# A two-layer decoder on eight cores: some 790 engine calls in a new order, and sigmoids computed as tanh

## The chip, the cores and the metric

The kernel runs on the 8 cores of one Trainium2 chip. Each core takes two of the sixteen sequences (T = 256 tokens of width 256) and holds every weight it needs, and no core waits for another. The metric is the device time of the slowest core in microseconds. Before the change it is 240.74 us, the median of 3 runs (239.0 to 247.97).

## The reference

`x` is (16, 128, 256). Each of six sublayers adds its result to `x`, after a layer norm of its input:

```
x = x + recurrence(layernorm(x))             # L0_attn:  gated linear recurrence
x = x + cross_attention(layernorm(x), ctx)   # L0_xattn: 16 heads of 128
x = x + ffn_fp8(layernorm(x))                # L0_ffn:   gelu gate, hidden 1024, fp8 rounding
x = x + retention(layernorm(x))              # L1_attn:  ternary weights, 16 heads of 16
x = x + gqa(layernorm(x), ctx)               # L1_xattn: 16 query heads, 4 key heads, RoPE, 256 keys
x = x + moe(layernorm(x))                    # L1_ffn:   16 experts, top 4, one shared
```

The sublayer whose arithmetic the change touches is the recurrence:

```
gate_x = sigmoid(block_diagonal_linear(x, ig_w, ig_b))
gate_a = sigmoid(block_diagonal_linear(x, ag_w, ag_b))
log_a  = -8.0 * gate_a * softplus(a_param)
a, a_square = exp(log_a), exp(2.0 * log_a)
x_in   = x * gate_x * sqrt(1 - a_square)     # the root is 1 at the first token
h[t]   = a[t] * h[t-1] + x_in[t]
```

## The kernel before

It is written instruction by instruction: `engines` holds one list of calls for each of the five queues (SP for transfers, POOL, PE, ACT, DVE), some 790 calls in all, and each call waits on semaphores and issues one to ten instructions. **An engine takes its calls strictly in the order written**, so a call whose inputs are late holds up all that stand behind it on that engine, and the order of the lists is the schedule. There is no planner at run time.

The two sequences (b = 0, 1) go through the six sublayers one after the other, shifted, so that one's attention overlaps the other's feed-forward. Within a sublayer the work is cut into units: 4 of cross attention for each sequence (`Cross`, units u = 0 to 7), 2 halves of the feed-forward, 4 of grouped-query attention for each sequence (`GroupedQuery`, u = 0 to 7), 5 groups of experts for each sequence (`Experts`). A unit of attention passes PE (queries), ACT and DVE (the high and low f16 halves, since most products are made of three f16 ones by `split_product`, L76 to L78), PE (scores), DVE (max), ACT (exp), POOL (probabilities, L613 and L1441), PE (transpose, mix, project), so the engines hand over to one another all the time.

- **PE.** `cross.pe_job(i)`, i = 0 to 15, makes keys and values from the context, and `gqa.pe_job(n)`, n = 0 to 7, those of the second attention. They depend on little and fill PE while a chain through the other engines runs. `norm_transpose` (L296) needs the whole norm of a sequence: `norm_stats` on DVE (L277 to L281), `norm_pow` on POOL (L286), `norm_apply` on DVE (L290). `pe_project` (L660) reads weight WO[n] out of `oss_weights_then_experts`.
- **ACT.** Besides the units' own calls it makes the high half of each weight (`hi`, L257). `act_weight` does that for the experts' weights. The recurrence's functions are Abs, Exp, Ln (`act_softplus`, L348 to L352), Sigmoid (L398), Exp (L407, L411) and Sqrt (L417); the compiler puts an ACT_TABLE_LOAD ahead of the first use of each set.
- **DVE.** The low halves (`lo`, L268), the norms, the rotations of the second attention (`dve_rotate`, L1252 to L1254), the scan (L440) and the additions to `x` (L1707 for the experts, 34 of them).
- **SP.** `load_piece(i)` brings one of 52 weight pieces, most through a ring of six slots. A load into a used slot waits for the split of the piece that lay there (`wait_split`), and all later loads wait behind it. `WK`, `WV`, `WQ`, `WO` belong to cross attention, `FFN_IN` to the feed-forward (its products wait for all six pieces), `GK`, `GV`, `GQ`, `GO` to the second attention, `MOE` to the experts.

The lines that the prediction follows are, for the start, L348 to L440 and `pe_hT` (L446); for cross attention, `pe_project` and `gqa.pe_job(0)`; for the feed-forward, `pe_x`, `pe_side` (L719) and `pe_out` (L780); for the end, `dve_silu`, `dve_product`, `dve_add` (L1648, L1657, L1707) and `moe.store`.

## Time and profile before

| | |
|---|---|
| runs | 240.74, 239.0, 247.97 us |
| the profiled execution | 240.41 us; span of its slowest core 238.3 us |
| spans of the eight cores | 234.3 to 238.3 us |
| busy on the slowest core | PE 210.6, DVE 178.5, ACT 159.3, POOL 93.5 us |
| weight traffic | 26.4 MB read, 112 GB/s over the span |

The execution's own time is 2.1 us more than the span of its slowest core. Busy times overlap, so only one of them can be what the span is made of, and which one must be read stretch by stretch: an engine that is busy for 90% of a stretch may still be waited for by nobody. On the page, a matmul's duration runs past the start of the next one, so PE's busy time is read together with the places at which it had nothing to start.

### The profile page before, as it was taken

How to read it: one execution, taken by the hardware profiler on the slowest of the kernel's cores; microseconds unless marked ns; L12 is line 12 of the kernel's file. 1: busy time of each engine (PE TensorE's matmuls, PEld its weight loads, DVE VectorE, ACT ScalarE, POOL GpSimd, SP SyncE). 2: the span in 40 equal slices, each digit the busy share in tenths (PEclk: the TensorE clock that was granted, in tenths of full speed). 3: DMA queues.
4: the chain of work that ended last, by engine and by line, in shares of the span. 5: the costliest groups of instructions: out<-in, count | busy, mean ns of one | idle time of the engine just before them, and what ended most of it. 6: DMA issues, size and time to landing. Idle time of an engine off the chain costs nothing.

```text
span 238.3 us, 5395 instructions; the slowest of 8 cores (234.3 to 238.3 us)
## 1 busy us (share of the span) xinstructions
PE 210.6 (88%) x1960; PEld 164.7 (69%) x1960; DVE 178.5 (75%) x377; ACT 159.3 (67%) x426; POOL 93.5 (39%) x109
## 2 busy tenths in 40 slices
PE   0598999999989999986499899997999999979981
PEld 0445979779977798743287576664889896669970
DVE  2558998869666869879868868877859975575983
ACT  2897479989889787597558658878958554213320
POOL 5300106513762144307644547966370551101520
PEclk9999999999999999999979999999999999989998
DMA  6999896998003934408002005120800200000000
GB/s 113 306 325 327 231 369 230 261 331 302 3 0 119 265 107 133 157 1 220 3 0 67 3 0 159 42 66 23 235 11 4 65 3 0 3 1 3 22 3 22
DMA packets 8665, 27.02 MB, mean 113 GB/s; under 512 B 1088, under 2 KB 1856, under 8 KB 8512
## 3 DMA queue, kind: packets, MB, share of 16 engines
q1 hardware_dynamic: 8640, 26.68, 36.9%
q8 instruction: 16, 0.26, 0.4%
q14 instruction: 9, 0.07, 0.1%
HBM read 26.42 MB, written 0.26 MB: 112 GB/s over the span
## 4 chain that ended last, share of the span: by engine, by line
PE 58%; DVE 13%; issue 12%; ACT 6%; POOL 6%; DMA 2%; SPq 1%; DVEq 0%; ACTq 0%; POOLq 0%
PE ps L76 9%; PE ps L78 9%; PE ps L77 9%; PE ps L660 6%; PE ps L1474 5%; PE ps L1490 4%; PE ps L520 3%; PE ps L642 3%; DMA columns<-in_columns 2%; DVE keys_and_tables L1412 2%; PE ps L1456 2%; DVE x_residual L1707 1%; POOL oss_keys_values_then_gqa L1441 1%; PE ps L296 1%; DVE x_normed L290 1%
## 5 line engine op out<-in xcount | busy, mean ns | idle before, releaser
L76 PE MATMUL ps<-xT_parts,oss_weights_then_experts 128*128 128x128 f16 x184 | 33.3, 224 | 0.0
L78 PE MATMUL ps<-xT_parts,oss_weights_then_experts 128*128 128x128 f16 x184 | 33.3, 225 | 0.0
L77 PE MATMUL ps<-xT_parts,oss_weights_then_experts 128*128 128x128 f16 x184 | 33.3, 224 | 0.0
L268 DVE SCALAR_TENSOR_TENSOR oss_weights_then_experts<-staging_ring,oss_weights_then_experts 128x768 f16<-128x768 f32 (+1 forms) x23 | 23.9, 1056 | 2.7 <-ACT oss_weights_then_experts L257 2.7
L286 POOL TENSOR_TENSOR small<-small,neghalf 128x1 f32<-128x1 f32 x12 | 6.7, 559 | 45.0 <-DVE small L281 45.0
L1672 POOL TENSOR_TENSOR retention_then_experts<-gqa_weights,retention_then_experts 128x512 f16<-128x512 f32 (+1 forms) x10 | 10.3, 1035 | 33.1 <-ACT retention_then_experts L1666 33.1
L1707 DVE SCALAR_TENSOR_TENSOR x_residual<-ps,retention_then_experts,x_residual 128x256 f32<-128x256 f32 x34 | 16.4, 483 | 8.6 <-PE ps L78 7.1
L257 ACT ACTIVATE oss_weights_then_experts<-staging_ring 128x768 f16<-128x768 f32 (+1 forms) x23 | 21.0, 931 | 2.4 <-PE ps L660 2.4
L1441 POOL TENSOR_TENSOR oss_keys_values_then_gqa<-oss_keys_values_then_gqa,keys_and_tables 128x1024 f32<-128x1024 f32 x8 | 16.4, 2047 | 12.2 <-DVE keys_and_tables L1436 12.2
L1427 ACT ACTIVATE oss_keys_values_then_gqa<-ps,keys_and_tables 128x256 f32<-128x256 f32 x32 | 17.8, 574 | 3.0 <-DVE keys_and_tables L1416 2.7
L613 POOL TENSOR_TENSOR work<-work,small 128x512 f32<-128x512 f32 x8 | 10.0, 1255 | 24.0 <-DVE small L608 24.0
L76 PEld LDWEIGHTS ps<-xT_parts,oss_weights_then_experts 128*128 128x128 f16 x184 | 18.6, 101 | 1.0 <-DVE work L493 0.6
L77 PEld LDWEIGHTS ps<-xT_parts,oss_weights_then_experts 128*128 128x128 f16 x184 | 18.6, 101 | 0.8 <-issue 0.5
L78 PEld LDWEIGHTS ps<-xT_parts,oss_weights_then_experts 128*128 128x128 f16 x184 | 18.5, 101 | 0.0
L660 PE MATMUL ps<-oss_weights_then_experts,work 128*128 128x256 f32 x64 | 15.7, 388 | 0.0
L520 PE MATMUL ps<-gqa_weights,ctxT_raw 128*128 128x512 f32 x32 | 15.5, 619 | 0.0
L1490 PE MATMUL ps<-gqa_weights,oss_keys_values_then_gqa 128*128 128x256 f32 x64 | 15.4, 384 | 0.0
L1474 PE MATMUL ps<-oss_keys_values_then_gqa 128*128 128x512 f32 x32 | 15.4, 603 | 0.0
L1666 ACT CAST retention_then_experts<-gqa_weights 128x512 f16<-128x512 f32 (+1 forms) x10 | 5.6, 558 | 14.2 <-DVE gqa_weights L1657 9.8
L1490 PEld LDWEIGHTS ps<-gqa_weights,oss_keys_values_then_gqa 128*128 128x128 f32 x64 | 11.5, 190 | 1.9 <-ACT oss_keys_values_then_gqa L1482 0.6
L660 PEld LDWEIGHTS ps<-oss_weights_then_experts,work 128*128 128x128 f32 x64 | 11.5, 190 | 1.7 <-ACT work L650 0.2
L1464 ACT COPY oss_keys_values_then_gqa<-ps 128x512 f32<-128x512 f32 x16 | 9.1, 599 | 5.2 <-PE ps L1456 5.2
(258 smaller groups left out, 692.1 us busy)
## 6 DMA issues: line engine op xcount, KB each, us to landing
staging_ring<-in_piece SPq DMA_DIRECT2D x22, 512.0 KB, 9.4
staging_ring<-in_piece SPq DMA_DIRECT2D x17, 384.0 KB, 3.9
gqa_weights<-in_piece SPq DMA_DIRECT2D x8, 512.0 KB, 8.5
oss_weights_then_experts<-in_piece SPq DMA_DIRECT2D x4, 512.0 KB, 10.0
gqa_weights<-in_ret_weights SPq DMA_DIRECT2D x1, 1024.0 KB, 19.0
x_residual<-in_x SPq DMA_DIRECT2D x2, 128.0 KB, 3.1
ctxT_raw<-in_piece SPq DMA_DIRECT2D x1, 256.0 KB, 4.6
out<-x_residual SPq DMA_DIRECT2D x2, 128.0 KB, 1.7
```

Of the source, the lines that this page charges most:

```text
L76: nc.tensor.matmul(out, a[0], b[0], start=start, stop=False, skip_group_check=True)
L77: nc.tensor.matmul(out, a[0], b[1], start=False, stop=False, skip_group_check=True)
L78: return nc.tensor.matmul(out, a[1], b[0], start=False, stop=stop, skip_group_check=True)
L257: self.nc.scalar.activation(self.parts[i][0], self.slot(i), ACT.Copy, scale=WS if i != CTX else 1.0).then_inc(self.s_whi, 1)
L268: self.nc.vector.scalar_tensor_tensor(out=self.parts[i][1], in0=self.slot(i), scalar=WS if i != CTX else 1.0, in1=self.parts[i][0], op0=AL ...
L520: ins = c.nc.tensor.matmul(bank, c.ctx_raw[:, k * T + b * S:k * T + (b + 1) * S], w[:, k, :], start=k == 0, stop=k == KT - 1, skip_group_c ...
L660: ins = c.nc.tensor.matmul(c.bank(self.O_BANK)[:, 0:D], self.mix[:, j * S:(j + 1) * S], w[:, j, :], start=n == 0 and j == 0, stop=n == sel ...
L1427: ins = self.c.nc.scalar.activation(self.probs[u % 2][:, h, :], self.c.bank(self.S_BANK + f)[:, j * KEYS:(j + 1) * KEYS], ACT.Exp, scale=s ...
L1441: self.c.nc.gpsimd.tensor_tensor(p, p, self.rinv.unsqueeze(2).to_broadcast([P, REP, KEYS]), ALU.mult).then_inc(self.s_p, 1)
L1474: ins = self.c.nc.tensor.matmul(self.c.bank(self.C_BANK), self.v[b][:, i, g * HD:(g + 1) * HD], self.pT[:, i, :], start=i == 0, stop=i == ...
L1490: ins = c.nc.tensor.matmul(c.bank(self.O_BANK)[:, 0:D], self.mix[:, h * S:(h + 1) * S], w[:, h, :], start=h == 0, stop=h == REP - 1, skip_ ...
L1707: c.nc.vector.scalar_tensor_tensor(out=c.x[:, b, :], in0=self.down_bank(b, i, p)[:, j * D:(j + 1) * D], scalar=self.combine[:, b, e:e + 1] ...
```

## The change

It does four things.

- The recurrence's sigmoids become tanh, by sigmoid(z) = (1 + tanh(z/2)) / 2. The halves are carried into the biases (a new small DVE instruction makes them), the coefficients of the two exponentials (now also given as bias), the product with `x` (now scalar_tensor_tensor) and the root (scale 0.25 and bias 0.25, so that it is half of what it was).
- The tables of ACT are loaded by hand at four places: one with Exp and Ln at the very start, one with Exp and Tanh after Ln, the one with Sqrt ahead of the root, and the one with Exp and Tanh again right after it. No other function needs another.
- A memset of one column (0.25) is added on POOL.
- All five lists are put in a new order. About 290 of the some 790 calls stand elsewhere. No call is added to or taken from a list. What each call issues is unchanged but for those named above.

The diff, cut to its core (the lists of moved calls are shown only where the prediction speaks of them):

```diff
         self.bn = small.take([P, B, 6], F32)
         self.mv = small.take([P, B, 2], F32)
         self.veps, self.rstd = small.take([P, B], F32), small.take([P, B], F32)
+        self.quarter = small.take([P, 1], F32)
         self.small = small
+        nc.gpsimd.memset(self.quarter, 0.25).then_inc(self.s_const, 1)
 
...
         self.gate_w = w.take([P, KT * 2, P], F32)
         cols = Bump(c.cols)
+        self.both_biases = c.cols[:, KT * 2 * RD + KT:KT * 2 * RD + 3 * KT]
         self.compact = cols.take([P, KT * 2, RD], F32)
         self.a_param, self.ig_b, self.ag_b, self.qkv_norm, self.proj_norm, self.norm_w = (cols.take([P, KT], F32) for _ in range(6))
         self.mag, self.lnp, self.pos, self.coef, self.coef2 = (c.small.take([P, KT], F32) for _ in range(5))
+        self.half_bias = c.small.take([P, 2 * KT], F32)
 
...
@@ -343,25 +347,29 @@
     ABS, EXP, LN, X_T, SIG, DECAY, ROOT = 1, 2, 3, 4, 4, 8, 13
 
     def act_softplus(self, act):
+
         nc = self.c.nc
+        act.preload_act_table_set("natural_log_exp_and_others")
         act.wait_ge(self.c.s_cols, 16)
         nc.scalar.activation(self.mag, self.a_param, ACT.Abs).then_inc(self.s_act, 1)
         act.wait_ge(self.s_act, self.ABS)
         nc.scalar.activation(self.mag, self.mag, ACT.Exp, scale=-1.0).then_inc(self.s_act, 1)
         act.wait_ge(self.s_act, self.EXP)
         nc.scalar.activation(self.lnp, self.mag, ACT.Ln, bias=1.0).then_inc(self.s_act, 1)
+        act.preload_act_table_set("exp_and_others")
 
     def dve_coef(self, dve):
 
         nc = self.c.nc
         dve.wait_ge(self.c.s_cols, 16)
+        nc.vector.tensor_scalar(self.half_bias, self.both_biases, 0.5, None, ALU.mult).then_inc(self.s_coef, 1)
         nc.vector.tensor_scalar(self.pos, self.a_param, 0.0, None, ALU.max).then_inc(self.s_coef, 1)
-        dve.wait_ge(self.s_coef, 1)
+        dve.wait_ge(self.s_coef, 2)
         dve.wait_ge(self.s_act, self.LN)
         nc.vector.tensor_tensor(self.pos, self.pos, self.lnp, ALU.add).then_inc(self.s_coef, 1)
-        dve.wait_ge(self.s_coef, 2)
-        nc.vector.tensor_scalar(self.coef2, self.pos, -16.0, None, ALU.mult).then_inc(self.s_coef, 1)
-        nc.vector.tensor_scalar(self.coef, self.pos, -8.0, None, ALU.mult).then_inc(self.s_coef, 1)
+        dve.wait_ge(self.s_coef, 3)
+        nc.vector.tensor_scalar(self.coef2, self.pos, -8.0, None, ALU.mult).then_inc(self.s_coef, 1)
+        nc.vector.tensor_scalar(self.coef, self.pos, -4.0, None, ALU.mult).then_inc(self.s_coef, 1)
...
             ins.then_inc(self.s_gate, 1)
 
-    def act_sigmoid(self, act):
-        for gate, (out, bias) in enumerate(((self.gate_x, self.ig_b), (self.gate_a, self.ag_b))):
+    def act_tanh(self, act):
+
+        act.wait_ge(self.s_coef, 1)
+        for gate, out in enumerate((self.gate_x, self.gate_a)):
             act.wait_ge(self.s_gate, gate + 1)
             for k in range(KT):
-                self.c.nc.scalar.activation(out[:, k, :], self.c.bank(self.GATE_BANKS[gate])[:, k * T:(k + 1) * T], ACT.Sigmoid,
-                                            bias=bias[:, k:k + 1]).then_inc(self.s_act, 1)
+                at = gate * KT + k
+                self.c.nc.scalar.activation(out[:, k, :], self.c.bank(self.GATE_BANKS[gate])[:, k * T:(k + 1) * T], ACT.Tanh, scale=0.5,
+                                            bias=self.half_bias[:, at:at + 1]).then_inc(self.s_act, 1)
 
     def act_decay(self, act):
 
         nc = self.c.nc
-        act.wait_ge(self.s_coef, 4)
+        act.wait_ge(self.s_coef, 5)
         act.wait_ge(self.s_act, self.SIG + 2 * KT)
         for k in range(KT):
-            nc.scalar.activation(self.square[:, k, :], self.gate_a[:, k, :], ACT.Exp,
-                                 scale=self.coef2[:, k:k + 1]).then_inc(self.s_act, 1)
+            nc.scalar.activation(self.square[:, k, :], self.gate_a[:, k, :], ACT.Exp, scale=self.coef2[:, k:k + 1],
+                                 bias=self.coef2[:, k:k + 1]).then_inc(self.s_act, 1)
         act.wait_ge(self.s_act, self.DECAY + KT)
         for k in range(KT):
-            nc.scalar.activation(self.gate_a[:, k, :], self.gate_a[:, k, :], ACT.Exp,
-                                 scale=self.coef[:, k:k + 1]).then_inc(self.s_act, 1)
+            nc.scalar.activation(self.gate_a[:, k, :], self.gate_a[:, k, :], ACT.Exp, scale=self.coef[:, k:k + 1],
+                                 bias=self.coef[:, k:k + 1]).then_inc(self.s_act, 1)
 
     def act_root(self, act):
         nc = self.c.nc
         act.wait_ge(self.s_dve, 2)
-        nc.scalar.activation(flat(self.square), flat(self.square), ACT.Sqrt, bias=1.0).then_inc(self.s_act, 1)
+        act.wait_ge(self.c.s_const, 3)
+        act.preload_act_table_set("sqrt_and_others")
+        nc.scalar.activation(flat(self.square), flat(self.square), ACT.Sqrt, scale=0.25, bias=self.c.quarter).then_inc(self.s_act, 1)
+        act.preload_act_table_set("exp_and_others")
 
     def dve_gated(self, dve):
         dve.wait_ge(self.s_act, self.SIG + KT)
         dve.wait_ge(self.s_gate, 2)
-        self.c.nc.vector.tensor_tensor(flat(self.xT), flat(self.xT), flat(self.gate_x), ALU.mult).then_inc(self.s_dve, 1)
+        self.c.nc.vector.scalar_tensor_tensor(out=flat(self.xT), in0=flat(self.gate_x), scalar=1.0, in1=flat(self.xT), op0=ALU.add,
+                                              op1=ALU.mult).then_inc(self.s_dve, 1)
 
     def dve_neg(self, dve):
...
         nc.vector.memset(first[0], 0.0).then_inc(self.s_dve, 1)
         dve.wait_ge(self.s_act, self.ROOT)
-        nc.vector.memset(first[1], 1.0).then_inc(self.s_dve, 1)
+        nc.vector.memset(first[1], 0.5).then_inc(self.s_dve, 1)
         dve.wait_ge(self.s_dve, 4)
...
     @block.sync
     def _(sp):
+        rec.load(sp, 1)
         rec.load(sp, 0)
-        rec.load(sp, 1)
         c.load_piece(sp, CTX)
         c.load_columns(sp)
         c.load_piece(sp, WK)
         c.load_piece(sp, WK + 1)
         c.load_piece(sp, WV)
+        c.load_piece(sp, WV + 1)
         c.load_piece(sp, WK + 2)
-        c.load_piece(sp, WV + 1)
         c.load_piece(sp, WV + 2)
         c.load_piece(sp, WV + 3)
...
         c.load_piece(sp, WQ[1])
         c.load_piece(sp, WQ[3])
         c.load_rows(sp)
+        c.load_piece(sp, FFN_IN)
         c.load_piece(sp, WQ[2])
+        c.load_tables(sp)
+        c.load_piece(sp, FFN_IN + 1)
+        c.load_piece(sp, FFN_IN + 2)
         c.load_piece(sp, WO[3])
-        c.load_piece(sp, FFN_IN)
+        c.load_piece(sp, GK_CTX)
+        c.load_piece(sp, WO[2])
         ret.load_weights(sp)
-        c.load_piece(sp, FFN_IN + 1)
+        c.load_piece(sp, FFN_IN + 4)
+        c.load_piece(sp, WO[1])
         c.load_piece(sp, FFN_IN + 3)
-        c.load_piece(sp, FFN_IN + 2)
-        c.load_piece(sp, GK_CTX)
+        c.load_piece(sp, FFN_IN + 5)
         c.load_piece(sp, WO[0])
-        c.load_tables(sp)
-        c.load_piece(sp, WO[1])
-        c.load_piece(sp, FFN_IN + 4)
-        c.load_piece(sp, FFN_IN + 5)
-        c.load_piece(sp, WO[2])
         c.load_piece(sp, GV_CTX)
-        c.load_piece(sp, GQ[2])
+        c.load_piece(sp, GQ[0])
         c.load_piece(sp, GK)
         c.load_piece(sp, GV)
...
     def _(pool):
         c.pool_identity(pool)
-        ret.pool_zero(pool)
+        gqa.pool_masks(pool)
+        c.norm_pow(pool, 1, 0)
         c.norm_pow(pool, 0, 0)
-        c.norm_pow(pool, 1, 0)
         rec.pool_gate_weights(pool)
         c.norm_pow(pool, 0, 1)
         c.norm_pow(pool, 1, 1)
+        ret.pool_distance(pool)
         cross.pool_probs(pool, 0)
-        ret.pool_distance(pool)
...
-        c.norm_pow(pool, 0, 2)
-        ret.pool_vectors(pool)
-        cross.pool_probs(pool, 5)
+        cross.pool_probs(pool, 6)
         c.norm_pow(pool, 0, 3)
-        cross.pool_probs(pool, 6)
-        gqa.pool_masks(pool)
+        gqa.pool_keys(pool, 2)
         cross.pool_probs(pool, 7)
-        gqa.pool_keys(pool, 2)
         c.norm_pow(pool, 1, 2)
         ret.pool_rms(pool, 0)
...
         gqa.pool_rotate(pool, 0)
+        gqa.pool_rotate(pool, 1)
         c.norm_pow(pool, 1, 3)
-        gqa.pool_rotate(pool, 1)
         gqa.pool_rms(pool, 1)
...
-        cross.pe_mix(pe, 0)
-        cross.pe_scores(pe, 3)
-        gqa.pe_job(pe, 0, cross, ffn)
-        ret.pe_total(pe, cross)
         cross.pe_project(pe, 0)
         cross.pe_mix(pe, 1)
+        ret.pe_total(pe, cross)
         cross.pe_transpose(pe, 2)
         cross.pe_scores(pe, 4)
         cross.pe_project(pe, 1)
+        cross.pe_transpose(pe, 3)
         cross.pe_mix(pe, 2)
-        cross.pe_transpose(pe, 3)
         cross.pe_queries(pe, 5)
         cross.pe_project(pe, 2)
         cross.pe_mix(pe, 3)
         cross.pe_scores(pe, 5)
         cross.pe_project(pe, 3)
+        gqa.pe_job(pe, 0, cross, ffn)
         cross.pe_queries(pe, 6)
+        ffn.pe_x(pe, 0, cross)
         cross.pe_transpose(pe, 4)
-        gqa.pe_keys(pe, 0)
-        ffn.pe_x(pe, 0, cross)
         ffn.pe_side(pe, 0, 0, 0, cross, ret)
         ffn.pe_side(pe, 0, 0, 1, cross, ret)
         ffn.pe_side(pe, 0, 1, 0, cross, ret)
+        cross.pe_mix(pe, 4)
+        gqa.pe_keys(pe, 0)
+        cross.pe_scores(pe, 6)
...
         moe.pe_down(pe, 1, 0, 0, gqa)
         moe.pe_down(pe, 1, 0, 1, gqa)
         moe.pe_down(pe, 1, 1, 0, gqa)
+        moe.pe_gate_up(pe, 1, 3)
         moe.pe_down(pe, 1, 1, 1, gqa)
-        moe.pe_gate_up(pe, 1, 3)
         moe.pe_down(pe, 1, 2, 0, gqa)
+        moe.pe_down(pe, 1, 2, 1, gqa)
         moe.pe_gate_up(pe, 1, 4)
-        moe.pe_down(pe, 1, 2, 1, gqa)
         moe.pe_down(pe, 1, 3, 0, gqa)
         moe.pe_down(pe, 1, 3, 1, gqa)
...
     @block.scalar
     def _(act):
+        c.hi(act, CTX)
         rec.act_softplus(act)
         rec.act_xT(act)
-        c.hi(act, CTX)
         c.hi(act, WK)
+        rec.act_tanh(act)
         c.hi(act, WK + 1)
-        rec.act_sigmoid(act)
+        rec.act_decay(act)
         c.hi(act, WK + 2)
-        rec.act_decay(act)
         rec.act_root(act)
         c.hi(act, WK + 3)
         c.hi(act, WQ[0])
-        c.norm_hi(act, 0, 1, 0)
+        cross.act_job(act, 4)
         c.hi(act, WQ[1])
-        cross.act_job(act, 4)
         cross.act_job(act, 5)
         cross.act_job(act, 6)
+        c.norm_hi(act, 0, 1, 0)
         cross.act_queries(act, 0)
...
         gqa.act_exp(act, 0, 0)
         gqa.act_exp(act, 0, 1)
-        moe.act_weight(act, 5, cross)
         gqa.act_squares(act, 3, cross)
-        moe.act_weight(act, 6, cross)
+        gqa.act_exp(act, 1, 0)
+        gqa.act_exp(act, 1, 1)
+        gqa.act_queries(act, 2)
         gqa.act_probs(act, 0, 0)
         ret.act_square(act, 1)
-        gqa.act_queries(act, 2)
         gqa.act_probs(act, 0, 1)
-        gqa.act_exp(act, 1, 0)
-        gqa.act_exp(act, 1, 1)
+        moe.act_weight(act, 7, cross)
+        moe.act_weight(act, 6, cross)
+        moe.act_weight(act, 8, cross)
+        moe.act_weight(act, 3, cross)
         gqa.act_mix(act, 0)
...
-        moe.dve_add(dve, 0, 4, 0)
         moe.dve_silu(dve, 1, 1)
         moe.dve_product(dve, 1, 1)
+        moe.dve_add(dve, 0, 4, 0)
         moe.dve_silu(dve, 1, 2)
         moe.dve_product(dve, 1, 2)
         moe.dve_add(dve, 1, 0, 0)
         moe.dve_add(dve, 1, 0, 1)
         moe.dve_add(dve, 1, 1, 0)
-        moe.dve_add(dve, 1, 1, 1)
         moe.dve_silu(dve, 1, 3)
         moe.dve_product(dve, 1, 3)
+        moe.dve_add(dve, 1, 1, 1)
         moe.dve_add(dve, 1, 2, 0)
+        moe.dve_silu(dve, 1, 4)
         moe.dve_add(dve, 1, 2, 1)
-        moe.dve_silu(dve, 1, 4)
         moe.dve_product(dve, 1, 4)
         moe.dve_add(dve, 1, 3, 0)
         moe.dve_add(dve, 1, 3, 1)
```

Elsewhere in the lists, the new order has on DVE `ffn.dve_add(1)` ahead of `gqa.dve_keys(4)` where it stood behind it; `c.lo(FFN_IN + 5)` ahead of `cross.dve_max(3)` where it stood behind `cross.dve_queries(5)`; and on PE `ffn.pe_side(1, 0, 1)` ahead of `gqa.pe_x(0)` and `ffn.pe_side(1, 1, 1)` behind `gqa.pe_job(5)`, where both stood between `gqa.pe_x(0)` and `gqa.pe_job(4)`.

## Rows read from the trace of the kernel before

**Rows 1.** The page, busy time, share of the span and instructions of each engine
```profile
PE 210.6 (88%) x1960; PEld 164.7 (69%) x1960; DVE 178.5 (75%) x377; ACT 159.3 (67%) x426; POOL 93.5 (39%) x109
```
**Rows 2.** Windows: length; busy PE, PEld, DVE, ACT, POOL; clock; DMA share; GB/s
```profile
13.00:60.00 47.00, 46.19 (x475) 35.74 (x474) 38.34 (x72) 38.99 (x97) 10.93 (x10) 1.00 0.93 294
...
98.00:120.00 22.00, 15.50 (x107) 9.18 (x106) 17.82 (x42) 16.58 (x51) 10.79 (x14) 1.00 0.30 88
120.00:123.50 3.50, 3.50 (x21) 2.86 (x20) 2.78 (x7) 2.30 (x11) 1.20 (x2) 0.51 0.00 0
...
212.00:215.50 3.50, 3.50 (x39) 3.50 (x36) 2.77 (x15) 0.64 (x4) 0.00 (x0) 0.52 0.01 2
```
**Rows 3.** Span and mean granted TensorE clock of the fastest and slowest core
```profile
core 1: 234.3 us, clock 0.999
core 2: 238.3 us, clock 0.981
```
**Rows 4.** Timeline of ACT to 36 us: start, duration, instruction, idle before it
```profile
0.78 1.28 ACT L348 ACT_TABLE_LOAD   x1 [0.78 <-PEq L2608]
...
11.85 1.28 ACT L398 ACT_TABLE_LOAD   x1
...
18.84 1.28 ACT L417 ACT_TABLE_LOAD   x1
20.13 0.63 ACT L417 ACTIVATE work<-work 128x512 f32<-128x512 f32 x1
...
26.86 0.37 ACT L301 CAST xT_parts<-ps 128x256 f16<-128x256 f32 x1 [4.20 <-PE ps L296]
...
34.29 1.28 ACT L599 ACT_TABLE_LOAD   x1
```
**Rows 5.** Timeline of PE, where it waits for the scan
```profile
22.98 0.44 PE L446 MATMUL ps<-ident,work 128*128 128x128 f32 x2 [0.74 <-DVE work L440]
```
**Rows 6.** Timeline of PE about 52 us and 70 us
```profile
51.91 0.38 PE L76 MATMUL ps<-gqa_weights,ctxT_parts 128*128 128x512 f16 x1
...
53.34 0.46 PE L660 MATMUL ps<-oss_weights_then_experts,work 128*128 128x256 f32 x1
...
69.76 0.41 PE L296 MATMUL ps<-ident,x_normed 128*128 128x128 f32 x2 [0.43 <-DVE x_normed L290]
70.64 0.45 PE L719 MATMUL ps<-oss_weights_then_experts,ffn_weights 128*128 128x128 fp8e4 x5 [0.47 <-ACT oss_weights_then_experts L702]
```
**Rows 7.** Timeline of PE, 103 to 119 us, the waits
```profile
103.61 0.44 PE L296 MATMUL ps<-ident,x_normed 128*128 128x128 f32 x2 [0.96 <-ACT oss_keys_values_then_gqa L1236]
110.92 0.38 PE L76 MATMUL ps<-gqa_weights,xT_parts 128*128 128x512 f16 x1 [1.81 <-DVE work L1254]
...
118.90 0.41 PE L296 MATMUL ps<-ident,x_normed 128*128 128x128 f32 x2 [1.92 <-DVE x_normed L290]
```
**Rows 8.** Timeline of DVE, POOL and ACT, 102 to 121 us
```profile
102.93 0.41 DVE L290 TENSOR_SCALAR x_normed<-x_residual,small 128x256 f32<-128x256 f32 x1
...
114.86 0.68 DVE L1153 SCALAR_TENSOR_TENSOR oss_keys_values_then_gqa<-ps,oss_keys_values_then_gqa 128x512 f16<-128x512 f32 x1
...
117.41 1.34 DVE L290 TENSOR_SCALAR x_normed<-x_residual,small 128x256 f32<-128x256 f32 x1 [0.67 <-POOL small L286]
...
117.34 1.26 POOL L1353 TENSOR_TENSOR work<-work 128x512 f32<-128x512 f32 x1
...
120.86 0.88 ACT L257 ACTIVATE oss_weights_then_experts<-staging_ring 128x768 f16<-128x768 f32 x1
```
**Rows 9.** DMA issues: count, KB each, median us to landing; then SP's timeline
```profile
oss_weights_then_experts<-in_piece SPq DMA_DIRECT2D x4, 512.0 KB, 10.0
...
41.21 0.67 SPq L244 DMA_DIRECT2D oss_weights_then_experts<-in_piece  x1
```
**Rows 10.** Timeline of DVE, the end
```profile
223.41 4.41 DVE L1707 SCALAR_TENSOR_TENSOR x_residual<-ps,retention_then_experts,x_residual 128x256 f32<-128x256 f32 x8
...
231.94 2.76 DVE L1707 SCALAR_TENSOR_TENSOR x_residual<-ps,retention_then_experts,x_residual 128x256 f32<-128x256 f32 x5 [0.24 <-PE ps L78]
```

454 lines of the change are left out of this document (228 added, 226 removed).

## The prediction

> **What bounds the kernel now.** I read the page's busy times first. PE leads with 210.6 us of 238.3 [rows 1], and no other engine comes near it, so the question is where PE has nothing to start. The windows answer it. From 13 to 60 us PE is busy for 46.19 of 47.00 us [rows 2]: work taken out of that stretch shortens it one for one, while a chain on another engine that ends sooner there gains only what PE waits for it. From 98 to 120 us PE is busy for 15.50 of 22.00 us, and DVE and ACT for 17.82 and 16.58 [rows 2]; this is the one loose stretch, in which a chain through ACT, DVE and POOL sets the pace. Third, the clock: it stands at about half (its level of 1.2 GHz instead of 2.4) from 120.0 us, right behind the loose stretch, and again from 212 us [rows 2], which only the slowest core has twice. The fastest core has almost no such time and is 4.0 us shorter [rows 3]. Then I went through the timelines for the waits that PE really has.
>
> **The change part by part.** The sum is made against the profiled execution, 240.41 us (2.1 us more than its span); the median of the runs shown is 240.74.
>
> *Tables, and the start.* Six table loads stand in ACT's timeline, each 1.28 us; rows 4 show four of them. The first, at 0.78, lies beside the first transfers. After the change there are four: that one, one after Ln, one ahead of the root and one after it. Ahead of the root three non-hidden loads become one, and the root's own stays, so 2 x 1.28 = 2.57 us leave ACT's queue there. The load at 34.29 moves to about 20 us, ahead of a wait of 4.20 us that ACT has anyway [rows 4], and costs nothing; were that wait gone, it would cost its 1.28 us again. Of all this PE sees little: it has context jobs to run, and waits for the scan just once, 0.74 us [rows 5]. I take -0.8. The ends are 0 (the new order of hi and lo around the chain hands the time back) and -2.6 (all of it). The new DVE multiplication of the biases is as small as its neighbours and lies under the wait for the logarithm. POOL does the masks in place of the longer zeroing ahead of the first norm, and that zeroing goes behind cross.pool_probs(3), where POOL waits for the reciprocals; if it did not, probs(4) would be late.
>
> The rows put the load at 1.28 us and the root starts 0.01 us behind it [rows 4]. The Trainium skill ("ScalarE: Activation LUTs", What ACT_TABLE_LOAD costs) counts about 2.66 us for every switch, with a drain after the load, and some 93 ns for each per-partition bias. By it, an estimate, the two loads would be worth 5.3 us and the five new biases would cost 0.5; the sum stays with the rows.
>
> *From 50 to 73 us.* gqa.pe_job(0) runs at 51.91, ahead of the first project, for 53.34 - 51.91 = 1.43 us with the two tiny sums behind it [rows 6]. It now stands behind project(3). There PE waits 0.43 us for the normed x and 0.47 us for its rounding [rows 6]. The job fills both, and the full stretch ahead of them gets shorter by as much: -0.9. Ends: 0 (all after project(3) is set by the chain project, add, norm, feed-forward, and the job only pushes it) and -1.4. In this place the order of the transfers matters. WO[0], WO[1] and WO[2] are loaded in reverse, so WO[0] takes the place in the stream that WO[2] has: issued at 41.21, with a median of 10.0 us to landing [rows 9], about 51.2. The first project would want it at 53.34 - 1.43 - 0.8 = 51.1. That is no margin; I cost it at nothing, since ring slots are given back in an order that leaves fewer transfers waiting, and the DMA share up to 60 us is 0.93 [rows 2], so the stream has 7% to win.
>
> *From 98 to 120 us.* The chain that ends in PE's wait of 1.92 us at 118.90 [rows 7] is rotate(1), the low half of the keys (0.68 us), the residual, its norm, and an apply of 1.34 us where the same instruction on the same shape takes 0.41 elsewhere; POOL's rotate(1) runs beside it, from 117.34 for 1.26 us [rows 8]. In the new order the residual goes ahead of the 0.68 us, and rotate(1) ahead of the norm's power on POOL, so that it is over when the apply comes. Together 0.68 + 0.93 = 1.6 us, of which I take -1.2, because rotate(1) itself now stands ahead of the power and may hold it. The two halves of the feed-forward that PE gets as filling go into waits of 0.96 and 1.81 us [rows 7], but the second of those ends with ACT's and DVE's chain, whose work is the same, so they add nothing. Ends: -0.3 and -1.6.
>
> *From 120 to 140 us.* Two castings of expert weights, 0.88 us each [rows 8], leave ACT's queue between exp(0) and probs(0) of the second attention and come back behind. PE is nearly full there, so I take -0.5 between -1.8 (both) and +0.5 (they come back ahead of mix(0), four together).
>
> *The end.* DVE does 8 additions in 4.41 us from 223.41 and then silu and product of group 3 of the experts; the last five take 2.76 us from 231.94 [rows 10]. Two of the eight now stand behind that product, and PE makes its gate ahead of one down product more. But DVE is almost gapless there, with a wait of 0.24 us ahead of its last additions [rows 10], and all 34 additions remain: -0.3, between 0 and -1.2.
>
> *The clock.* A stretch of 3.4 us at half costs about 1.7 us. I leave both on the slowest core: 0, with the ends -3.4 (none) and +1.7 (a third).
>
> *The other moved calls*, most of the some 290: 0. Their ends come from the one collision that rows show, 1.34 against 0.41 us [rows 8]; two or three such, made or lost, are 2.5 us either way.
>
> The sum: -0.8 - 0.9 - 1.2 - 0.5 - 0.3 = -3.7, so 240.41 - 3.7 = 236.7 us, 1.7% under the median. I call 2% (4.8 us, so under 235.9 or over 245.6) what a measurement of this kernel can tell from no change.
>
> **The rivals.**
>
> *The clock does not fall.* The falls follow loose stretches, and cores without them exist [rows 3]. If the stretch up to 120 us loses some 1.5 us of waiting, the first fall may go on all cores, and with a different phase of the end the second too. One gone gives 236.7 - 1.7 = 235.0, both 233.3; middle 234.3. For: the waits shrink on all cores at once. Against: 6.5 us of idle time in that stretch [rows 2] do not become 0. Chance 0.38.
>
> *The transfers are the bound at 50 us.* FFN_IN + 5 and WO[0] land when they do, DVE stands before max(3) for the one, PE before the first project for the other, and what the start and the job won (-1.7) is waited away, and with WO[0] at 52.0 us instead of 51.1 another 0.9: 236.7 + 1.7 + 0.9 = 239.3. For: WO[0] has no margin. Against: the share of 0.93. Chance 0.10.
>
> *Slower.* The same place, but SP itself blocks: a load into a ring slot now stands ahead of WO[0] while its slot is still waiting for a low half that DVE makes late, and DMA runs dry. PE waits for as long as WO[0] is later than 51.1 us, and the stop brings a further fall of the clock (1.7). It decides the sign once WO[0] lands later than 51.1 + 3.7 - 1.7 = 53.1 us, and makes it slower by 2% at 58; at 59 us it gives 236.7 + 7.9 + 1.7 = 246.3. For: three feed-forward pieces and 1 MB of retention weights now stand ahead of WO[0]. Against: in the trace SP is through with the same set of loads at 41.21 [rows 9], so the low halves that they wait for are made by then. Chance 0.06.
>
> *The change does not do what it says* on the path: the tables' 2.57 us is hidden by PE's jobs altogether and the start gives 0, for 237.5. That lies inside the forecast's case.
>
> **How the numbers follow.** Forecast 0.46, clock 0.38, transfers 0.10, slower 0.06. Under 235.9 lies the clock's case, 0.38; over 245.6 the slower one, 0.06; between them 0.56. The likeliest case is 236.7, by itself 235 to 239. The range takes in the clock's case down to 232.5 (both falls gone and some of the rest) and up to 240.5, which holds the transfers' case and ends at no change; what is left outside is the slower case and the tails, under 0.2.
>
> **What would show it.** Four table loads, the last near 20 us, and PE's wait ahead of L446 at most 0.1 us; gqa.pe_job(0) behind the last L660 of the first sequence, with no wait ahead of L296 and L719; the apply near 117 us at 0.41 us and PE's wait there under 1 us; L1666 and L1672 of group 3 about 1 us sooner. The clock's rival shows as cores with spans under 232 us and no half clock before the end, the transfers' as a wait ahead of the first L660 that a DMA ends. The forecast is wrong if PE waits somewhere new for more than 2 us, or if its idle time from 98 to 120 us stays above 6 us.

## The result, and the profile after

The changed kernel takes **255.22 us** (median of 4 runs, 254.76 to 255.45) beside 239.87 us for the one before (4 runs, 238.59 to 247.97): a ratio of 1.0653, 95% interval 1.0528 to 1.0777. It is slower, where 236.7 us was forecast. The profiled execution took 254.76 us. The ratios in this document leave out executions in which one die ran slower than the other; those in which cores of both dies were slow are in them.

The page of the slowest core, core 6, answers to [rows 1]; its second row is TensorE's granted clock in 40 slices, in tenths of full speed.

```profile
PE 229.4 (91%) x1960; PEld 179.2 (71%) x1960; DVE 178.2 (70%) x378; ACT 160.0 (63%) x425; POOL 90.1 (36%) x110
...
PEclk9998888888888888888888888888999999999997
```

PE does the same 1960 products and is busy for 18.8 us more; the other engines are as before. So nothing was added to the work: PE ran slower, over 25 of the 40 slices. The spans and clocks of the cores, which answer to [rows 3], say on which cores:

```profile
core 1: 231.3 us, clock 0.997
core 2: 250.2 us, clock 0.890
core 3: 250.6 us, clock 0.891
core 4: 232.3 us, clock 0.997
...
core 6: 252.8 us, clock 0.876
core 7: 252.4 us, clock 0.875
```

The four cores that keep their clock take 231.3 to 234.8 us (cores 5 and 0, not shown, 231.9 and 234.8), where before all eight took 234.3 to 238.3. But two **pairs**, 2-3 and 6-7, one on each die, took 250.2 to 252.8 us, 18 to 21 us more than core 4. The windows (length; busy PE, PEld, DVE, ACT, POOL; clock; DMA share; GB/s) show how, first of core 6, then of core 2, then of core 1:

```profile
13.00:18.50 5.50, 5.50 (x15) 2.99 (x14) 2.05 (x4) 4.55 (x9) 0.00 (x0) 1.00 0.99 333
18.50:60.00 41.50, 41.26 (x415) 33.20 (x414) 31.82 (x61) 30.54 (x69) 11.88 (x12) 0.81 0.79 257
...
110.00:178.60 68.60, 63.23 (x432) 42.56 (x432) 53.30 (x118) 49.26 (x159) 36.57 (x42) 0.81 0.29 94
178.60:240.00 61.40, 59.60 (x615) 49.59 (x614) 45.50 (x106) 32.97 (x84) 20.92 (x20) 1.00 0.08 23
```

```profile
60.00:110.00 50.00, 46.96 (x451) 37.68 (x448) 39.44 (x82) 40.66 (x117) 14.08 (x19) 1.00 0.34 101
110.00:178.60 68.60, 64.65 (x408) 45.37 (x409) 52.05 (x109) 48.82 (x160) 38.19 (x41) 0.81 0.24 72
178.60:240.00 61.40, 60.17 (x584) 50.50 (x582) 39.03 (x91) 23.07 (x51) 17.39 (x16) 0.81 0.01 3
```

```profile
110.00:178.60 68.60, 63.95 (x517) 47.55 (x518) 57.82 (x121) 55.14 (x178) 43.18 (x46) 1.00 0.21 72
```

There is a **third level of the clock**, 0.81 of full speed (some 1.95 GHz between 1.2 and 2.4), which the trace of before does not contain. It does not last 3.4 us as the half level does [rows 2]. On cores 6 and 7 it begins at 18.5 us and ends at 178.6 us; on cores 2 and 3 it begins at 110.0 us and stays for 136 us, nearly to the end. From 110.0 to 178.6 us core 2 gets through 408 products and core 1 through 517. Where there is no trace, the mean clock over a pair has to tell the two apart: it is 0.876 with the early fall here and 0.89 with the one near 110 us. In what follows a pair at 0.88 to 0.90 is taken for one that fell near 110 us; this is read off the traced cases and not seen in the others. The 18 to 21 us on the slow pairs are more than the 15 us that the change lost, so nothing besides that clock is needed for the loss.

### The profile page after: what moved, and what is told of

It is laid out like the page before. It is cut to its first block, busy times and chain, and to the rows that moved or that the text cites. A ratio compares the mean times of both kernels' runs of the same rounds, so it can differ in the third digit from the quotient of the medians.

```text
span 252.8 us, 5398 instructions; the slowest of 8 cores (231.3 to 252.8 us)
## 1 busy us (share of the span) xinstructions
PE 229.4 (91%) x1960; PEld 179.2 (71%) x1960; DVE 178.2 (70%) x378; ACT 160.0 (63%) x425; POOL 90.1 (36%) x110
## 4 chain that ended last, share of the span: by engine, by line
PE 81%; DVE 8%; ACT 6%; DMA 2%; issue 2%; SPq 0%; DVEq 0%; ACTq 0%
PE ps L76 12%; PE ps L78 12%; PE ps L77 12%; PE ps L675 7%; PE ps L1489 6%; PE ps L1505 6%; PE ps L535 4%; PE ps L657 3%; PE ps L1471 3%; DVE x_residual L1722 2%; PE ps L1033 2%; DMA ctxT_raw<-in_piece 2%; PE ps L993 2%; PE ps L1388 2%; PE ps L398 1%
## 5 line engine op out<-in xcount | busy, mean ns | idle before, releaser
L78 PE MATMUL ps<-xT_parts,oss_weights_then_experts 128*128 128x128 f16 x184 | 33.6, 226 | 0.0
L77 PE MATMUL ps<-xT_parts,oss_weights_then_experts 128*128 128x128 f16 x184 | 33.6, 226 | 0.0
L270 DVE SCALAR_TENSOR_TENSOR oss_weights_then_experts<-staging_ring,oss_weights_then_experts 128x768 f16<-128x768 f32 (+1 forms) x23 | 24.7, 1077 | 1.8 <-ACT oss_weights_then_experts L259 1.8
L628 POOL TENSOR_TENSOR work<-work,small 128x512 f32<-128x512 f32 x8 | 8.7, 1086 | 34.4 <-DVE small L623 34.4
L77 PEld LDWEIGHTS ps<-xT_parts,oss_weights_then_experts 128*128 128x128 f16 x184 | 18.7, 101 | 0.7 <-issue 0.6
L675 PE MATMUL ps<-oss_weights_then_experts,work 128*128 128x256 f32 x64 | 18.8, 447 | 0.0
L78 PEld LDWEIGHTS ps<-xT_parts,oss_weights_then_experts 128*128 128x128 f16 x184 | 18.6, 101 | 0.0
L535 PE MATMUL ps<-gqa_weights,ctxT_raw 128*128 128x512 f32 x32 | 17.1, 680 | 0.0
L1489 PE MATMUL ps<-oss_keys_values_then_gqa 128*128 128x512 f32 x32 | 16.5, 640 | 0.0
L1505 PE MATMUL ps<-gqa_weights,oss_keys_values_then_gqa 128*128 128x256 f32 x64 | 16.3, 401 | 0.0
L675 PEld LDWEIGHTS ps<-oss_weights_then_experts,work 128*128 128x128 f32 x64 | 13.5, 222 | 2.3
L76 PE MATMUL ps<-gqa_weights,xT_parts 128*128 128x512 f16 x24 | 10.3, 430 | 2.9 <-DVE work L1269 1.9
L76 PE MATMUL ps<-ctxT_parts,oss_weights_then_experts 128*128 128x128 f16 x64 | 12.9, 239 | 0.0
```

Of the source, the lines that this page charges most:

```text
L76: nc.tensor.matmul(out, a[0], b[0], start=start, stop=False, skip_group_check=True)
L77: nc.tensor.matmul(out, a[0], b[1], start=False, stop=False, skip_group_check=True)
L78: return nc.tensor.matmul(out, a[1], b[0], start=False, stop=stop, skip_group_check=True)
L270: self.nc.vector.scalar_tensor_tensor(out=self.parts[i][1], in0=self.slot(i), scalar=WS if i != CTX else 1.0, in1=self.parts[i][0], op0=AL ...
L535: ins = c.nc.tensor.matmul(bank, c.ctx_raw[:, k * T + b * S:k * T + (b + 1) * S], w[:, k, :], start=k == 0, stop=k == KT - 1, skip_group_c ...
L675: ins = c.nc.tensor.matmul(c.bank(self.O_BANK)[:, 0:D], self.mix[:, j * S:(j + 1) * S], w[:, j, :], start=n == 0 and j == 0, stop=n == sel ...
```

## The experiments

Each was timed in executions spread over some minutes, beside the kernel before. What is counted for each is the pairs of cores at the lower clock, since one such pair sets the time of the execution. A slow pair is one with a mean clock under 0.96; sides 0,1 and 1,1 are two PE calls that the new order moves (e9 to e12). All the runs together (chips A to D are the four that the experiments ran on; the second last column counts pairs with a mean clock of 0.88 to 0.90, the last all other slow pairs):

| kernel | chip | executions | with a slow pair | pairs that fall near 110 us | other slow pairs |
|---|---|---|---|---|---|
| before | A, B, C, D | 54 | 10 | 0 of 216 | 11 |
| after, first measured | not told | 4 | 4 | 2 of 16 | 4 |
| e1 after, again | A | 6 | 4 | 7 of 24 | 0 |
| e13 after, again | C | 7 | 2 | 2 of 28 | 0 |
| e2 tanh only | A | 6 | 1 | 0 of 24 | 2 |
| e3 new order to 65 us | A | 6 | 0 | 0 of 24 | 0 |
| e5 new order 67 to 100 us | A | 6 | 0 | 0 of 24 | 0 |
| e4 new order from 65 us | A | 8 | 6 | 10 of 32 | 0 |
| e6, e15 new order from 100 us | A, C | 8, 8 | 8, 8 | 22, 16 of 32 | 0, 1 |
| e7 key job back | A | 7 | 5 | 5 of 28 | 1 |
| e8 quiet data | A | 6 | 1 | 0 of 24 | 2 |
| e9 side 1,1 ahead | B | 6 | 3 | 1 of 24 | 2 |
| e10 side 0,1 back | B | 8 | 5 | 0 of 32 | 6 |
| e11, e16 both sides back | B, C | 6, 6 | 2, 0 | 0 of 24, 0 of 24 | 2, 0 |
| e12 side 1,1 inside | B | 6 | 1 | 0 of 24 | 1 |
| e14 e6, both sides back | C | 6 | 0 | 0 of 24 | 0 |
| e17 e6, side 0,1 back | D | 8 | 7 | 9 of 32 | 1 |
| e18 e6, side 1,1 ahead | D | 8 | 7 | 12 of 32 | 1 |

**e1, the changed kernel once more.**

> The changed kernel once more, on one chip beside the others of this call. In the first profiled execution two pairs of cores (2 and 3, 6 and 7) ran at a granted clock of 0.81 for 136 to 160 us, with spans of 250.2 to 252.8 us, and the other four cores at a clock of 0.99 or more, with spans of 231.3 to 234.8. Theory A (the new order is what brings the 0.81 clock on): at least one pair at 0.81 in most executions, time again 254 to 256 us, while the kernel before shows it in at most one of five. Theory B (it belongs to the chip or the hour of the first measurement): here the changed kernel runs without it in most executions, at 232 to 235 us of span and 234 to 237 us of time, or the kernel before shows it as often.

252.72 us (236.14 to 252.95, 6 runs), before 241.43. Two executions without a slow pair took 236.14 and 236.48 us. So the kernel is one of about 236.3 us that on this chip mostly runs as one of 252. That is the forecast that puts it down to the order, but for one thing: the kernel before had slow pairs in 4 of 11 executions here, more than one in five, though none near 110 us.

**e2, tanh without the order.** All five lists stay as before; everything else of the change is kept.

```diff
-    <the five lists in the new order>
+    <the five lists of before, with rec.act_tanh for rec.act_sigmoid>
```

> The kernel before with the recurrence's new functions alone (tanh, tables, bias and scale of the exponentials and the root), all five lists in the old order. Theory A (the order brings the 0.81 clock on): no or rare 0.81 stretches, as before, and a time of 0 to 1.5 us under the kernel before, 238 to 240 us, since PE waits for the scan only 0.74 us there. Theory C (the shorter start by itself brings it on, since all PE work follows it more densely): pairs of cores at 0.81 in most executions, 250 us or more.

237.46 us (6 runs), ratio 0.9859 (0.9835 to 0.9884), one execution with slow pairs. The time is a little under the 238 to 240 us expected. The arithmetic's part brings most of the gain and none of the falls near 110 us.

**e3 to e6, the order by stretches.** In e3 every engine's list is new up to about 65 us and old behind; e4 is its mirror. e5 has the new order only from about 67 to 100 us, e6 only from about 100 us. On PE the seams are these:

```diff
 # e3 | e4: one list up to here, the other behind
         cross.pe_project(pe, 3)
 # e5 and e6: the same with a seam here
         ffn.pe_x(pe, 1, cross)
```

In e6, and in the kernels made from it (e14, e15, e17, e18), the low halves of some experts' weights are made against high halves of other pieces, so those kernels compute a different sixth sublayer; no instruction is missing.

> New functions; new order of all five lists up to the first sequence's cross attention (PE up to project(3), about 65 us), and behind it the old order of the rest. Theory A1 (what brings the 0.81 clock on is the dense PE stretch from 13 to 60 us in its new order; on cores 6 and 7 it began at 18.5 us): pairs of cores at 0.81 in most executions, about 250 to 256 us. Theory A2 (the part behind 65 us brings it on; on cores 2 and 3 it began at 110 us): as the kernel before, 236 to 240 us.

> The counterpart: new functions; old order of all five lists up to the first sequence's cross attention, and behind it the new order of the rest. Theory A1 (the dense stretch from 13 to 60 us in its new order brings the 0.81 clock on): as the kernel before or a little under it, 236 to 240 us. Theory A2 (the part behind 65 us): pairs of cores at 0.81 from about 100 us on in most executions, 248 to 254 us.

> New functions; old order to about 67 us, new order from there to about 100 us (through the second sequence's feed-forward input), old order of the rest. Of executions so far, 8 of 10 of the changed kernel and 6 of 8 of the one with the new order behind 67 us had a pair of cores at the 0.81 clock, against 5 of 15 of the kernel before, 1 of 6 with the functions alone and none of 6 with the new order only ahead of 67 us; the traced falls were at 110.0 to 110.2 us. Theory M (the new order between 67 and 100 us brings the fall at 110 us on): 4 or more of 6 executions with such a pair. Theory L (the order behind 100 us does): 0 to 2 of 6.

> New functions; old order to about 100 us, new order behind it. Theory L (what stands behind 100 us, where the feed-forward and the first projections of the second attention alternate, brings the fall at 110 us on): 4 or more of 6 executions with a pair at 0.81. Theory M: 0 to 2 of 6, and undisturbed cores at 232 to 235 us either way.

e3: 243.14 us, ratio 1.010 (1.0069 to 1.0131). e4: 252.69 us (237.1 to 254.5, 8 runs); without a slow pair 237.1 and 237.22. e5: 247.03 us, ratio 1.0253 (1.0187 to 1.032). e6: 251.97 us (251.12 to 252.97), each of its 8 executions with slow pairs. The slow pairs thus come with the order behind 100 us, and strongest with it alone. That e5 has none says less than it seems, as in its trace all eight cores stand at the half level at 110 us. e3 missed its forecast of 236 to 240 us, and e5 is slower too, for another reason, a new wait and the half level behind it: e3's PE waits 2.44 us for POOL ahead of key work (timeline and window of core 2), e5's waits 3.71 us for ACT on core 2, below, and up to 6.90 us on others.

```profile
72.99 0.78 PE L1312 MATMUL ps<-ident,keys_and_tables 128*128 128x128 f32 x4 [2.44 <-POOL keys_and_tables L1305]
...
73.00:80.00 7.00, 6.24 (x42) 4.63 (x43) 1.95 (x5) 6.06 (x15) 1.04 (x1) 0.53 0.95 255
```

```profile
106.27 0.69 PE L298 MATMUL ps<-ident,x_normed 128*128 128x128 f32 x2 [3.71 <-ACT oss_keys_values_then_gqa L1251]
```

**e7, one call back at its place.**

```diff
+        gqa.pe_job(pe, 0, cross, ffn)
         cross.pe_project(pe, 0)
...
         cross.pe_project(pe, 3)
-        gqa.pe_job(pe, 0, cross, ffn)
```

> The changed kernel with one PE call, gqa.pe_job(0), back ahead of the first project of cross attention, so that PE waits again for the feed-forward's x near 70 us. The prediction put this call's new place at 0.9 us. Theory D (it is the lack of pauses in the 95 us ahead of 110 us that brings the 0.81 clock on): 0 to 2 of 6 executions with such a pair, and undisturbed cores 0.5 to 1 us longer (233 to 234 us). Theories M and L: 4 or more of 6, with the same 0.5 to 1 us.

254.46 us (237.56 to 256.76, 7 runs), 5 of 7 executions with a slow pair, five of the six pairs of the kind near 110 us, each 1 to 2 us longer than e1's. Those without one took 237.56 and 237.66 us against e1's 236.14 and 236.48. PE waits 1.23 us ahead of `pe_x(0)` there (core 1), and none in the changed kernel.

```profile
71.52 0.41 PE L298 MATMUL ps<-ident,x_normed 128*128 128x128 f32 x2 [1.23 <-DVE x_normed L292]
```

So the place of that job is worth some 1.3 us, where 0.9 was summed. The theory that a lack of pauses ahead of 110 us brings the clock down is out: the pause came back and the slow pairs stayed.

**e8, quiet data.** All products of weights and context get zeros, so the output is not the reference's; the instructions are the same.

```diff
-                                  scale=WS if i != CTX else 1.0).then_inc(self.s_whi, 1)
+                                  scale=0.0).then_inc(self.s_whi, 1)
...
-        self.nc.vector.scalar_tensor_tensor(out=self.parts[i][1], in0=self.slot(i), scalar=WS if i != CTX else 1.0,
+        self.nc.vector.scalar_tensor_tensor(out=self.parts[i][1], in0=self.slot(i), scalar=0.0,
```

> The changed kernel with scale 0 in the instructions that make the high and low halves of the context and of all split weights, so that the f16 products multiply by zeros; every instruction, shape and wait is as before, and the output is not the reference's. If the 0.81 clock answers to the current that the products draw: no pair at 0.81 in 6 executions, all at 232 to 237 us. If it answers to the times at which instructions run, or to the transfers: 4 or more of 6, as in the changed kernel.

235.91 us (6 runs), ratio 0.9789 (0.9733 to 0.9845). The fall near 110 us did not occur in 24 pairs, against 7 of 24 of the same instructions with real data on the same chip (e1) and 5 of 28 of e7, timed beside it. One execution still had two slow pairs of the other kind (mean clocks of 0.86 and 0.87). So the fall near 110 us hangs on the data, not on the instructions alone.

**e9 to e12, the two moved calls.** `ffn.pe_side(1, 0, 1)` and `ffn.pe_side(1, 1, 1)`, sides 0,1 and 1,1 below, make 8 fp8 products each for the second sequence's feed-forward; the expectations call them weight copies. In the new order its 32 such products stand as 16, 8 (side 0,1), and, behind the 18 wide products (512 columns each) of key job 4 and its neighbours, 8 (side 1,1).

```diff
 # e9: last side ahead
         ffn.pe_side(pe, 1, 0, 1, cross, ret)
+        ffn.pe_side(pe, 1, 1, 1, cross, ret)
         gqa.pe_x(pe, 0)
         gqa.pe_job(pe, 4, cross, ffn)
         gqa.pe_queries(pe, 0, ffn)
         gqa.pe_job(pe, 5, cross, ffn)
-        ffn.pe_side(pe, 1, 1, 1, cross, ret)
 # e10: side 0,1 behind gqa.pe_x(pe, 0), side 1,1 left
 # e11: both between gqa.pe_x(pe, 0) and gqa.pe_job(pe, 4), as before the change
 # e12: side 1,1 between gqa.pe_job(pe, 4) and gqa.pe_queries(pe, 0)
```

> The changed kernel with one PE call moved: ffn.pe_side(1, 1, 1) stands behind ffn.pe_side(1, 0, 1), ahead of gqa.pe_x(0), and no longer behind gqa.pe_job(5). So the 18 f16 products of 512 columns (job 4, queries 0, job 5; 4.04 us without a gap, on cores that fell the clock did so within 0.6 us of their end) are followed by PE's wait at once, and the wait of 1.0 us ahead of them stays. Theory T (the burst is one fp8 side too long): falls at 109 to 110 us in 0 to 2 of 6 executions. Theory P (a pause of 1.0 us and then a burst brings the fall on; with the old order the burst follows fp8 products after 0.12 us): 4 or more of 6.

> The changed kernel with ffn.pe_side(1, 0, 1) behind gqa.pe_x(0) instead of ahead of it, so that it fills about half of the wait of 1.0 us ahead of the 18 products; ffn.pe_side(1, 1, 1) stays behind them. Theory T: falls in 4 or more of 6 executions. Theory P: 0 to 2 of 6 if half a pause is no pause, else as many as in the changed kernel.

> The changed kernel with both sides between gqa.pe_x(0) and gqa.pe_job(4), as in the old order: no wait of 1.0 us ahead of the 18 products and no fp8 behind them. Theories T and P alike: falls at 109 to 110 us in 0 to 2 of 6 executions, spans of 231 to 235 us and a time of 235 to 237 us, so 1.5 to 2% under the kernel before. Theory R (PE's order there is not it; another engine's order behind 100 us is): 4 or more of 6 at 250 us or more.

> The changed kernel with ffn.pe_side(1, 1, 1) between gqa.pe_job(4) and gqa.pe_queries(0), so that eight fp8 products of 128 columns part the 18 products of 512 columns into 6 and 12; the wait of 1.0 us ahead of them stays. If what counts is how long the f16 products of 512 columns run on end: falls in 0 to 2 of 6 executions. If the whole of 4.5 us without a gap counts, or the pause: 4 or more of 6.

e9: 244.49 us (235.34 to 256.71). e10: 254.77 us (236.39 to 265.86). e11: 237.40 us, ratio 0.9853 (0.9797 to 0.991). e12: 236.56 us, ratio 0.9846 (0.9799 to 0.9893). They shared chip B with each other and with the kernel before, which itself had a slow pair in 4 of 11 executions there, but not with the changed kernel, so they could not tell the move from the chip. By the forecasts e9's one fall near 110 us speaks against a pause ahead of the products as the cause and e10's none against the products behind them, but without the changed kernel on that chip neither can be read.

**e13 to e16, chip and order told apart.** The changed kernel, the one with the new order behind 100 us, and both with the two calls moved back, on one chip.

```diff
 # e14: e6 with both sides back; e16: e11 again; e13, e15: after and e6 again
-        ffn.pe_side(pe, 1, 0, 1, cross, ret)
         gqa.pe_x(pe, 0)
+        ffn.pe_side(pe, 1, 0, 1, cross, ret)
+        ffn.pe_side(pe, 1, 1, 1, cross, ret)
         gqa.pe_job(pe, 4, cross, ffn)
         gqa.pe_queries(pe, 0, ffn)
         gqa.pe_job(pe, 5, cross, ffn)
-        ffn.pe_side(pe, 1, 1, 1, cross, ret)
```

> The changed kernel unaltered, on the chip of the three below. If the fall near 110 us belongs to the new order on every chip, pairs of cores with a span of 249 to 251 us at a clock near 0.89 are here in at least 4 of 24 pairs, as in the earlier two measurements (13 of 40 with all kinds). If it belongs to the chips of those measurements, there is at most 1 such pair, and the median is 236 to 238 us.

> The kernel with the new order behind 100 us alone, and TensorE's two weight copies of FFN block 1 (sides 0,1 and 1,1) both put behind the GQA normalization and ahead of key job 4, as before the change: no pause ahead of the 18 wide products of the key job, 16 copies before them. If the placing of these two calls brings the fall near 109 us, it is gone: at most 1 of 24 pairs, executions at 236 to 239 us. If another part of the order behind 100 us does it (the gates' order, later calls), 10 or more of 24 pairs fall and the time stays at 250 to 253 us.

> The kernel with the new order behind 100 us alone, once more, beside its moved form: on the chips where it ran first every execution had a pair at the lower clock, 22 of 32 pairs in all, 250 to 253 us. If the fall belongs to the kernel, again most executions are at 250 to 253 us; if it belongs to the chip, hardly one is, and the others lie near 237 to 239 us.

> The changed kernel with the two weight copies at their place of before the change, once more, on the chip of the changed kernel itself. If their place brings the fall near 110 us, none of 24 pairs has a span of 249 to 251 us while the changed kernel beside it has some; the executions without a fall are at 235.5 to 237 us. If the chip decides, this and the changed kernel show the same.

e13: 237.28 us (236.01 to 253.06, 7 runs), ratio 0.9863 (0.9808 to 0.9918). e14: 235.46 us, ratio 0.9809 (0.976 to 0.9858). e15: 251.44 us (250.89 to 255.01, 8 runs), ratio 1.0472 (1.0392 to 1.0552). e16: 237.41 us, ratio 0.9873 (0.9828 to 0.9918). In the order of e6 the **place of the two calls** decides: 17 slow pairs of 32 in e15, 16 of them near 110 us, and none of 24 in e14, side by side. In the changed kernel it is not shown, as e16's 0 of 24 beside e13's 2 of 28 is no difference. And the **chip** seems to set how often the changed kernel itself falls: 2 of 28 pairs here, 7 of 24 on chip A. e13's 2 pairs lie between its forecasts (at least 4, at most 1). The timeline of PE, core 2 of e15 and then core 4 of e14 (the products of L77 and L78 left out), shows what differs:

```profile
102.52 0.44 PE L298 MATMUL ps<-ident,x_normed 128*128 128x128 f32 x2 [0.51 <-ACT oss_keys_values_then_gqa L1251]
103.97 0.38 PE L76 MATMUL ps<-gqa_weights,xT_parts 128*128 128x512 f16 x1 [1.01 <-DVE xT_parts L307]
...
107.85 0.61 PE L734 MATMUL ps<-oss_weights_then_experts,ffn_weights 128*128 128x128 fp8e4 x8
109.82 0.42 PE L76 MATMUL ps<-gqa_weights,xT_parts 128*128 128x512 f16 x1 [1.36 <-DVE work L1269]
```

```profile
102.77 0.44 PE L298 MATMUL ps<-ident,x_normed 128*128 128x128 f32 x2 [0.96 <-ACT oss_keys_values_then_gqa L1251]
103.04 1.06 PE L734 MATMUL ps<-oss_weights_then_experts,ffn_weights 128*128 128x128 fp8e4 x16
104.22 0.38 PE L76 MATMUL ps<-gqa_weights,xT_parts 128*128 128x512 f16 x1
...
110.23 0.38 PE L76 MATMUL ps<-gqa_weights,xT_parts 128*128 128x512 f16 x1 [1.97 <-DVE work L1269]
```

In e15 the 18 wide products begin behind a wait of 1.01 us and 8 fp8 products follow them; in e14 they begin behind 16 fp8 products with hardly a gap, and a wait of 1.97 us follows. The clock of e15's core 2 falls at 109.2 us, in the wait behind those last products. The windows of e15, core 2 and then core 6, which kept its clock with the same instructions:

```profile
109.20:178.00 68.80, 65.48 (x413) 46.06 (x414) 51.99 (x109) 47.64 (x159) 38.38 (x41) 0.81 0.19 62
```

```profile
109.20:178.00 68.80, 63.81 (x507) 46.93 (x508) 58.08 (x121) 53.15 (x175) 41.96 (x45) 1.00 0.21 64
```

**e17 and e18, which of the two.** e17 puts back side 0,1 alone, e18 takes side 1,1 ahead of `gqa.pe_x(pe, 0)`, both in e6's order.

```diff
 # e17
-        ffn.pe_side(pe, 1, 0, 1, cross, ret)
         gqa.pe_x(pe, 0)
+        ffn.pe_side(pe, 1, 0, 1, cross, ret)
 # e18
         ffn.pe_side(pe, 1, 0, 1, cross, ret)
+        ffn.pe_side(pe, 1, 1, 1, cross, ret)
         gqa.pe_x(pe, 0)
...
-        ffn.pe_side(pe, 1, 1, 1, cross, ret)
```

> The kernel with the new order behind 100 us alone (17 of 32 pairs of cores at 0.81 when it was run last), and of its two moved weight copies one put back: side 0,1 stands behind the GQA normalization again, side 1,1 keeps its new place behind key job 5. So the shorter wait of 0.51 us in its middle is gone, and the 8 copies right behind the 18 wide products stay. If those copies, which keep TensorE busy to 109.9 us where it waited before, bring the fall near 109 us, 8 or more of the pairs fall again (250 to 252 us). If the work ahead of the products does, at most 1 does and the time is near 235.5 us.

> The same kernel with the other copy put back: side 1,1 stands ahead of the GQA normalization, so the 8 copies behind the 18 wide products are gone and TensorE waits there, while all 16 copies stand ahead of the normalization, and a wait of about 1.0 us ahead of the products stays. If the copies behind the products bring the fall, at most 1 of the pairs falls and the time is near 236 us. If the order ahead of the products does, 8 or more pairs fall (250 to 252 us). If each does its part, both of these kernels show some pairs, but fewer than 17 of 32.

e17: 251.45 us (234.06 to 254.5), e18: 252.15 us (234.67 to 255.62); 10 and 13 slow pairs of 32, all on cores 4 to 7, on a chip where the kernel before had none in 44. So the 8 products behind the wide ones are not needed (e18 has none), nor is side 0,1 ahead of `pe_x` (in e17 it is behind). That each of the two does its part is not excluded: both kernels have fewer such pairs than e15's 17, but on another chip. What the two share with e15, and not with e14, is a wait directly ahead of the 18 wide products; core 5 of e17, then of e18:

```profile
104.42 0.38 PE L76 MATMUL ps<-gqa_weights,xT_parts 128*128 128x512 f16 x1 [0.56 <-DVE xT_parts L307]
```

```profile
104.28 0.38 PE L76 MATMUL ps<-gqa_weights,xT_parts 128*128 128x512 f16 x1 [1.01 <-DVE xT_parts L307]
```

That PE goes from waiting straight into its longest run of wide f16 products fits the changed kernel, e14, e15, e17 and e18, e8 (the same step with zeros) and e11 and e16 (no such wait). It was not tried by itself, and e9, e10 and e12, which have the wait and fell near 110 us on one pair of 80 on chip B, speak for a second condition, the chip perhaps. It is argued, not shown.

## Why the prediction was wrong

The step that failed is **the clock**. The term was 0, between -3.4 and +1.7, and only the half level stood in it. It measured +18 to +21 us on the cores that fell, some 0.13 us for each microsecond at 0.81: from core 4 to core 2, 17.9 us for 136 us. The range could not hold the time because no row of before has the level, and the kernel before has slow pairs too: in 10 of 54 executions, which took 247.7 to 263.7 us, none of the kind near 110 us. The 247.97 us among its three runs was the one sign beforehand, and the prediction does not take it up. Its clocks are not on record; later executions of 247.72 and 248.05 us had a pair at 0.93 to 0.94.

The trace shows a level of 0.81, on two pairs of cores, each with the other pair of its die at 1.00 throughout, from 18.5 or 110.0 us on, held for 160 and 136 us. The Trainium skill ("TensorE: Matmul & The Clock Gate", Part 1, its note on the peak-current limiter) states a third clock of 13/16, set by a limit on the current, once three cores of a die run dense products, for a whole die at a time, for as long as its load lasts, and not with zeros. The size agrees (13/16 is 0.8125, the rows print 0.81) and so does e8 for the fall near 110 us. Three things do not: all eight cores ran the same dense products, and 44 of 54 executions of before had no slow pair; here pairs fell and not dies; and on cores 6 and 7 the level ended while PE stayed busy. The measurement decides. The rule would have made a rival, and it was not weighed; from the rows above its time would have been 236.7 + 17.9 to 20.5, or about 255 to 257 us.

The other terms summed to -3.7, and the executions without a slow pair did take 3.7 us less on chip C (median of e13's five 236.38 us, before 240.04); on chip A, from two executions, it was 4.6. **But the places were not those of the sum**, so that the total agrees is in part luck. The normalizations' transposes on PE are the same instruction in both kernels; here on core 1, which had no half level in either until its last 2 us, first before and then after (start, duration):

```profile
68.86 0.41 PE L296 MATMUL ps<-ident,x_normed 128*128 128x128 f32 x2 [0.43 <-DVE x_normed L290]
98.28 0.44 PE L296 MATMUL ps<-ident,x_normed 128*128 128x128 f32 x2 [0.36 <-DVE x_normed L290]
118.03 0.41 PE L296 MATMUL ps<-ident,x_normed 128*128 128x128 f32 x2 [1.92 <-DVE x_normed L290]
137.05 0.38 PE L296 MATMUL ps<-ident,x_normed 128*128 128x128 f32 x2
170.94 0.39 PE L296 MATMUL ps<-ident,x_normed 128*128 128x128 f32 x2
208.02 0.44 PE L296 MATMUL ps<-ident,x_normed 128*128 128x128 f32 x2 [1.34 <-DVE x_normed L290]
```

```profile
69.35 0.41 PE L298 MATMUL ps<-ident,x_normed 128*128 128x128 f32 x2
99.55 0.44 PE L298 MATMUL ps<-ident,x_normed 128*128 128x128 f32 x2 [0.36 <-DVE x_normed L292]
118.22 0.41 PE L298 MATMUL ps<-ident,x_normed 128*128 128x128 f32 x2 [0.86 <-DVE x_normed L292]
137.20 0.38 PE L298 MATMUL ps<-ident,x_normed 128*128 128x128 f32 x2
169.23 0.39 PE L298 MATMUL ps<-ident,x_normed 128*128 128x128 f32 x2
205.49 0.44 PE L298 MATMUL ps<-ident,x_normed 128*128 128x128 f32 x2 [1.34 <-DVE x_normed L292]
```

| stretch | change | forecast |
|---|---|---|
| to the transpose near 69 us | +0.5 | -1.7 |
| to 98 us | +0.8 | 0 |
| to 118 us | -1.1 | -1.2 |
| to 137 us | 0.0 | -0.5 |
| to 171 us | -1.9 | 0 |
| to 208 us | -0.8 | 0 |
| to the end (231.3 and 234.3) | -0.5 | -0.3 |

*The start* was forecast at -0.8 with four table loads and a wait ahead of the scan's transposes of at most 0.1 us. ACT's timeline and two rows of PE of the changed kernel, then the row of PE before, all of core 1:

```profile
0.80 1.28 ACT L259 ACT_TABLE_LOAD   x1 [0.80 <-PEq L2623]
5.68 0.63 ACT L259 ACTIVATE ctxT_parts<-ctxT_raw 128x512 f16<-128x512 f32 x1 [3.60 <-DMA ctxT_raw<-in_piece]
6.33 1.28 ACT L352 ACT_TABLE_LOAD   x1
...
8.31 1.28 ACT L359 ACT_TABLE_LOAD   x1
9.61 0.59 ACT L390 COPY work<-ps 128x512 f32<-128x512 f32 x1
```

```profile
10.25 3.78 PE L398 MATMUL ps<-work 128*128 128x256 f32 x8 [3.44 <-ACT work L390]
...
23.81 0.66 PE L461 MATMUL ps<-ident,work 128*128 128x128 f32 x4 [1.16 <-DVE work L455]
```

```profile
8.53 3.75 PE L390 MATMUL ps<-work 128*128 128x256 f32 x8 [1.39 <-ACT work L382]
```

There are five loads (the fourth and fifth, at 19.57 and 21.61, are not shown). `c.hi(CTX)`, moved to the head of ACT's list, waits 3.60 us for its transfer and gets a table load of its own at 0.80, so the hand-written one is no longer beside the first transfers but at 6.33, behind it; the copy that the gates' products need follows at 9.61, and PE waits 3.44 us for it, where before it waited 1.39 us and began at 8.53. The diff showed that call first in the list; its wait, and what stood behind it, was not counted. PE's wait ahead of the scan's transposes is 1.16 us, and the wait of 3.44 us passes the prediction's own mark for a wrong forecast, a new wait of more than 2 us. In e2, with the old order, there are four loads and no wait ahead of L461. The rows keep to 1.28 us for a load, as [rows 4] had it, and two exponentials with a bias take 1.09 us where two without took 0.91.

*The key job's move* is a gain, of 1.3 us for the 0.9 of the sum: no wait ahead of L298 at 69.35 any more, and e7 shows its price. The start's loss, 1.7 us at 10.25, ate it. The transfers, a rival, bound nothing: the first project, at 52.87 on core 1, waits for none.

*98 to 120 us* held in size, and in one of its two parts. The apply takes 0.41 us, not the 1.34 us of [rows 8], and PE's wait is 0.86 us, not 1.92 (DVE, core 1):

```profile
117.66 0.41 DVE L292 TENSOR_SCALAR x_normed<-x_residual,small 128x256 f32<-128x256 f32 x1 [0.68 <-POOL small L288]
```

The other part, the 0.68 us of the low half, was not won: that call (L1168, at 115.57) now stands behind the residual, but still ahead of the norm's statistics at 116.17. PE's idle time on core 1 went from 6.43 to 6.00 us (16.00 us busy of 22.00), less of a fall than the 1.2 of the sum and right at the prediction's mark of 6, since new waits came in. And no core of the changed kernel has the half level at 120 us; that rival was right in its mechanism and is where a part of the slowest core's gain comes from.

*120 to 140 us* missed: 0.0 for -0.5.

*The other moved calls* stood at 0, with the price of a collision of DVE with POOL as their ends. One such collision is 1.3 of the 1.9 us gained to 171 us. DVE and POOL of core 1 before, then of core 4 of e2:

```profile
159.34 1.17 DVE L1416 TENSOR_TENSOR keys_and_tables<-keys_and_tables 128x2 f32<-128x2 f32 x1
...
159.23 1.27 POOL L1353 TENSOR_TENSOR work<-work 128x512 f32<-128x512 f32 x1
...
160.99 0.63 PE L1456 MATMUL ps<-ident,oss_keys_values_then_gqa 128*128 128x128 f32 x4 [1.37 <-DVE x_residual L1498]
```

```profile
159.02 0.16 DVE L1431 TENSOR_TENSOR keys_and_tables<-keys_and_tables 128x2 f32<-128x2 f32 x1
...
159.27 1.27 POOL L1368 TENSOR_TENSOR work<-work 128x512 f32<-128x512 f32 x1
```

Before, DVE's instruction of two columns starts 0.11 us behind POOL's and takes 1.17 us; in e2 it starts 0.25 us ahead of it and takes 0.16 us, and PE's wait of 1.37 us is gone, with the order of before in every list. DVE's instruction takes 1.17 or 1.18 us on all eight cores of before and 0.16 us on all eight of e2. The blocked instruction ends with POOL's, at 160.51 and 160.50 us. A third of a microsecond of phase made 1.3 us, far from the lines that the arithmetic touches, and it is all that core 4 of e2 has over core 1 of before (233.0 and 234.3 us); the rest of e2's gain was not taken apart. DVE idles for 0.46 us ahead of the same kind of instruction one step earlier, at 158.44, before the change, and not in e2; why was not followed further. In the changed kernel DVE's second such instruction takes 0.18 us on core 1, and 0.91 on core 0.

*The end* held in size: -0.5 for -0.3. Its last five additions take the 2.76 us of [rows 10], now with no wait ahead of them.

*The rivals.* "The clock does not fall" gave 234.3 us and came true for the half level near 120 us; with the start's loss the executions without a slow pair stayed at 236.4. "Slower" had the right sign and the wrong mechanism; nothing of WO[0] or SP is in the waits.

What stays open: why the other slow pairs, of which the one trace begins near 18 us, come in so many of the kernels, that of before and e8 included, and took 4 of the first 16 pairs of the changed kernel but none of 52 in e1 and e13; and what the second condition of the fall near 110 us is.

## What to carry to other kernels

Before a new order is judged by its waits, look at the spread of the runs: one run 3% above the others may be a level of the clock that the profiled execution does not show, and a change of order can make it the rule. Time such a kernel in many executions on more than one chip, count pairs of cores by clock, and compare the cores that kept it: they told the 3.7 us of schedule from the 18 to 21 us of clock. Moving a call that waits for a transfer to the head of a queue costs what stands behind it, and a start-to-start comparison of one repeated instruction shows where a gain really is. Of the versions here e2 and e11 (again as e16) are the ones to use: 0.985 to 0.987 of the time of before, with no fall near 110 us in 72 pairs, on one and two chips. That is a gain under 2%, and the other slow pairs came in 3 of their 18 executions.

## What the runs showed of the hardware

- TensorE's granted clock has a level of 0.81 beside 1.00 and 0.5. It was granted to two neighbouring cores at a time (0-1, 2-3, 4-5, 6-7) and began on both within 0.4 us of each other (cores 2 and 3 of the changed kernel: 110.0 and 110.2 us). In e17 and e18 all 23 slow pairs were on cores 4 to 7. It lasted for 136 to 160 us in the changed kernel, and ended on cores 6 and 7 at 178.6 us, while PE stayed busy (59.60 of 61.40 us behind it).
- Core 4 of e18 stood at 0.81 from 109.1, at 0.50 from 111.7 to 114.9, and at 0.81 again from 115.1 us on: the lower level came between and did not end it.
- Two calls of 8 fp8 products each, moved by 2 to 4 us in a list, took the number of such pairs from 0 of 24 to 17 of 32 on one chip.
- With zeros in the products of weights and context the fall near 110 us did not occur in 24 pairs, and with real data in 7 of 24 on the same chip.
- A DVE tensor_tensor of 128x2 takes 0.16 us, and 1.17 us when it starts 0.11 us behind a POOL tensor_tensor of 128x512 that takes 1.27 us: both end together.
- An ACT table load takes 1.28 us, and the next activation starts 0.01 to 0.02 us behind it.
